# One product per head in half of the array's rows, in place of one block-diagonal product per pair of heads

**Trace summary.** One profiled execution on the slowest core, in us unless ns is written; L12 is line 12 of the kernel. 1 busy time (PEld: TensorE's weight loads), 2 busy tenths in 40 slices (PEclk: granted clock), 3 DMA queues, 4 the chain that ended last, 5 costly groups with the idle time before them and its releaser, 6 DMA issues.

```text
span 669.1 us, 11763 instructions
## 1 busy us (share of the span) xinstructions
PE 572.7 (86%) x3510; PEld 431.7 (65%) x3510; DVE 364.5 (54%) x956; ACT 251.9 (38%) x633; POOL 272.8 (41%) x246
## 2 busy tenths in 40 slices
PE   2999999999999999628878688969999999999640
PEld 2888888888888888624445356747666666666430
DVE  5223313330333133567888559856767766676178
ACT  2532342234224322167676343314444343443300
POOL 2780121021102100047776115556777776767400
PEclk9999999999999999957999799979999999999855
DMA  8289220002000000083310010017888788886183
GB/s 281 64 327 316 79 67 31 30 18 77 0 0 0 0 0 0 0 228 102 103 54 1 0 64 0 1 51 227 260 245 249 248 255 243 243 257 208 53 322 121
DMA packets 43570, 80.77 MB, mean 121 GB/s; under 512 B 5899, under 2 KB 19445, under 8 KB 43541
## 3 DMA queue, kind: packets, MB, share of 16 engines
q1 hardware_dynamic: 37397, 68.34, 32.3%
q0 software_dynamic: 6144, 12.08, 6.2%
HBM read 65.18 MB, written 15.73 MB: 121 GB/s over the span
## 4 chain that ended last, share of the span: by engine, by line
PE 63%; DVE 18%; issue 7%; ACT 4%; DMA 3%; SPq 2%; POOL 1%; DVEq 1%; POOLq 0%; ACTq 0%
PE ps L1172 24%; PE ps L1439 8%; PE ps L1459 5%; PE ps L1203 4%; PE ps L1216 4%; PE ps L1420 4%; DVE ohs L1061 4%; PE ps L1326 3%; DVE ysum L1144 3%; DVE aT_lo L860 2%; PE ps L1225 2%; PE ps L1379 2%; ACT aT_hi L600 2%; PE ps L1313 1%; DVE mx L933 1%
## 5 line engine op out<-in xcount | busy, mean ns | idle before, releaser
L434 POOL TENSOR_TENSOR w_lo<-w_raw,w_hi 128x1024 fp32r<-128x1024 f32 x16 | 38.0, 2382 | 170.8 <-ACT w_hi L588 170.8
L1439 PE MATMUL ps<-wgu_s,xeT 128*96 128x352 f32 x256 | 90.6, 477 | 0.4 <-DVE xeT L1087 0.4
L541 POOL DMA_INDIRECT xe<-h_rows,src_now x64 | 68.5, 1070 | 40.3 <-DVE dst_f L1079 28.8
L549 POOL DMA_INDIRECT y_rows<-oe,dst_now x64 | 65.6, 1026 | 23.4 <-issue 16.8
L1459 PE MATMUL ps<-wd_s,heT 96*96 96x256 f32 x256 | 65.8, 380 | 0.0
L1061 DVE TENSOR_TENSOR ohs<-slot_of,iota_c 128x768 bf16<-128x768 bf16 x65 | 61.9, 952 | 0.0
L1172 PE MATMUL ps<-w_hi,xT_hi 128*128 128x512 f32 x128 | 53.6, 419 | 0.0
L837 DVE COPY kv_s<-ps 64x260 f32<-64x260 f32 x32 | 13.6, 426 | 67.4 <-PE ps L1203 67.2
L1172 PE MATMUL ps<-w_hi,xT_lo 128*128 128x512 f32 x128 | 50.3, 393 | 0.0
L1172 PE MATMUL ps<-w_lo,xT_hi 128*128 128x512 f32 x128 | 50.0, 391 | 0.0
L1439 PEld LDWEIGHTS ps<-wgu_s,xeT 128*96 128x96 f32 x256 | 37.8, 166 | 18.7 <-issue 1.7
(11 more groups left out here) (177 smaller groups left out, 1319.5 us busy)
## 6 DMA issues: line engine op xcount, KB each, us to landing
wgu_s<-in_wgu SPq DMA_DIRECT2D x64, 352.0 KB, 4.1
wd_s<-in_wd SPq DMA_DIRECT2D x64, 176.0 KB
y_rows<-zeros SPq DMA_DIRECT2D x16, 384.0 KB, 5.9
y_t<-y_rows SPq DMA_DIRECT2D x8, 768.0 KB, 4.7
k_raw<-in_ctx SPq DMA_DIRECT2D x24, 128.0 KB, 2.4
q_raw<-q_rows SPq DMA_DIRECT2D x24, 128.0 KB, 2.7
w_raw<-in_wq SPq DMA_DIRECT2D x4, 512.0 KB, 5.6
w_raw<-in_wk SPq DMA_DIRECT2D x4, 512.0 KB, 3.9
```

The costliest lines, as they stand in the source:

```text
L434: pool.tensor_tensor(w_lo[:, part, :], w_raw[:, part, :], w_hi[:, part, :].bitcast(F32), ALU.subtract).then_inc(s["w_lo_ready"], 1)
L541: pool.indirect_dma_start(xe[:, i, :], None, h_rows, bass.IndirectOffsetOnAxis(ap=src_now[:, i:i + 1], axis=0), bounds_check=bound, oob_is ...
L549: pool.indirect_dma_start(y_rows, bass.IndirectOffsetOnAxis(ap=dst_now[:, i:i + 1], axis=0), oe[:, i, :], None, bounds_check=bound, oob_is ...
L1439: ins = pe.matmul(ps[0:CAP, i % 2, 0:2 * M], xeT[:, i % 2, k, :], wgu_s[:, i % RING, k * 2 * M:(k + 1) * 2 * M], start=(k == 0), stop=(k = ...
```

**Starting point.**

| what | before |
|---|---|
| three runs | 666.42, 666.91 and 670.67 us, median 666.91 us |
| span of the profiled execution (no time of its own beside it) | 669.1 us |
| TensorE busy, whole span | 572.7 us (86%) |
| TensorE busy, 20 to 295 us (linear attention) | 256.59 of 275.00 us |
| its granted clock there | 0.98 |
| VectorE, ScalarE busy there | 90.04 us, 93.48 us |

**Computes.**

```python
q = relu(proj(Wq)); k = relu(proj(Wk)); v = proj(Wv)      # (b, 32, 256, 64)
kv = einsum('bhsd,bhse->bhde', k, v)
qkv = einsum('bhsd,bhde->bhse', q, kv)
normalizer = einsum('bhsd,bhd->bhs', q, k.sum(axis=2))
out = qkv / clip(normalizer, 1e-06, None)[..., None]
return out.transpose(0, 2, 1, 3).reshape(b, s, INNER) @ Wo + bo
```

**Modification.**

`kv_s` loses its zero blocks: the block of the even head of a pair lies in partitions 0 to 63, that of the odd head in partitions 64 to 127. `heads` makes two products per pair, each with 64 partitions of the queries and of `kv_s`, and 65 columns. The even heads go to the bank `HO`, the odd heads to `HO + 1` (before, pairs 0 and 1 went to the first, pairs 2 and 3 to the second). `norm_heads` writes its results back in the order of the heads. A memset of `kv_s` goes, and the counts that waited for it.

```diff
@@ -162,7 +162,7 @@
         qT = in_attention("qT", [P, PAIRS, T])
         k_s = in_attention("k_s", [P, TB, GROUP])
         v_s = in_attention("v_s", [P, TB, 2 * PAIRS, HEAD + 1])
-        kv_s = in_attention("kv_s", [P, PAIRS, 2, HEAD + 1])
+        kv_s = in_attention("kv_s", [P, PAIRS, HEAD + 1])
         rn = in_attention("rn", [P, 2 * PAIRS])
         a_s = in_attention("a_s", [P, TB, 2 * PAIRS, HEAD])
         aT_hi = in_attention("aT_hi", [P, PAIRS, S], F32R)
...
@@ -426,7 +426,6 @@
             pool.memset(ones_row[:, :], 1.0).then_inc(s["consts"], 1)
             pool.memset(eps_t[:, :], EPS).then_inc(s["consts"], 1)
             pool.memset(v_s[:, :, :, HEAD:HEAD + 1], 1.0).then_inc(s["consts"], 1)
-            pool.memset(kv_s[:, :, :, :], 0.0).then_inc(s["consts"], 1)
             def split(g, part):
...
@@ -834,7 +833,7 @@
                 kv = ps[:, KV:KV + 2, :].rearrange("p a (c n) -> p (a c) n", c=2)
                 for h in range(2):
                     r = slice(h * HEAD, (h + 1) * HEAD)
-                    ins = nc.vector.tensor_copy(kv_s[r, :, h, :], kv[r, :, h * (HEAD + 1):(h + 1) * (HEAD + 1)])
+                    ins = nc.vector.tensor_copy(kv_s[r, :, :], kv[r, :, h * (HEAD + 1):(h + 1) * (HEAD + 1)])
                 ins.then_inc(s["kv_laid"], 1)
             def norm_heads(N, t):
...
@@ -849,7 +848,7 @@
                 at_least(dve, s["aT_made"], n - TB + 1)
                 for c in range(2):
-                    ins = nc.vector.scalar_tensor_tensor(out=a_s[:, t, c * PAIRS:(c + 1) * PAIRS, :],
+                    ins = nc.vector.scalar_tensor_tensor(out=a_s[:, t, :, :].rearrange("p (h c) n -> p c h n", c=2)[:, c],
                                                          in0=inverse[:, c].broadcast_to([P, PAIRS, HEAD]), scalar=1.0 / FLOOR,
                                                          in1=ho[:, c, :, 0:HEAD], op0=ALU.min, op1=ALU.mult)
                 ins.then_inc(s["heads_normed"], 1)
...
@@ -1212,9 +1211,10 @@
                 at_least(pe, s["heads_normed"], N * TB + t)
                 for p in range(PAIRS):
-                    w = 2 * (HEAD + 1)
-                    ins = pe.matmul(ps[:, HO + p // 2, (p % 2) * w:(p % 2 + 1) * w], qT[:, p, (b * TB + t) * P:(b * TB + t + 1) * P],
-                                    kv_s[:, p, :, :].rearrange("p a n -> p (a n)"), start=True, stop=True)
+                    for h in range(2):
+                        r = slice(h * HEAD, (h + 1) * HEAD)
+                        ins = pe.matmul(ps[:, HO + h, p * (HEAD + 1):(p + 1) * (HEAD + 1)],
+                                        qT[r, p, (b * TB + t) * P:(b * TB + t + 1) * P], kv_s[r, p, :], start=True, stop=True)
                 ins.then_inc(s["heads_made"], 1)
             def transpose_heads(N, t):
```

More of the change, by code:

```diff
@@ L588, in split @@
                 nc.scalar.copy(w_hi[:, part, :], w_raw[:, part, :]).then_inc(s["w_hi_ready"], 1)
-            act.wait_ge(s["consts"], 5)
+            act.wait_ge(s["consts"], 4)
             root(1, range(TILES // 2))
@@ L1001, in _ @@
             groups = iota_e[:, 0:NG].rearrange("p (a n) -> p a n", a=1).broadcast_to([P, TILES, NG])
-            dve.wait_ge(s["consts"], 17)
+            dve.wait_ge(s["consts"], 16)
             for n in range(TOPG):
@@ L1158, in transpose_rows @@
                     ins.then_inc(s["xT_made"], 1)
-            pe.wait_ge(s["consts"], 5)
+            pe.wait_ge(s["consts"], 4)
             pe.wait_ge(s["bo_loaded"], 16)
@@ L1397, in _ @@
             pe.wait_ge(s["mask_ready"], 1)
-            pe.wait_ge(s["consts"], 17)
+            pe.wait_ge(s["consts"], 16)
             for j in range(TILES):
```

**Predicted.** The prediction took TensorE to set the pace where the change acts. With the work inside a call even, it added 9.6 us of drains (32 x 0.3) to 667 us, giving about 676 us, range 655 to 698.

**Effect.** The changed kernel took 679.17 us (median of 4 runs, 678.58 to 680.73), the kernel before 667.47 us (median of 4 runs, 666.42 to 670.67). The medians are 11.7 us apart.

What follows compares the result with a forecast made beforehand.

Steps and rivals of the forecast that it cites:

- half the columns save nothing: In `heads`, 65 columns for 130 give no gain by themselves, as a 128-column load of about 190 ns sets the step.
- The estimate of 0.119 us: Step per record in `heads`, taken from the gate product's 3.8 us for 32 records with 64 columns behind each load.
- the halves work side by side, in pairs: In `heads`, the two row halves overlap: 8 steps of 0.119 us, 0.95 us a call, no gain; assumed, shown by no row.
- the prediction's case without overlap: Halves in `heads` run one after the other: 16 x 0.119 = 1.90 us a call, 31 us more, 698 us.
- going into the halved array and out of it costs 0.15 us each: Drain where TensorE changes between whole and halved array, twice per call of `heads`: 32 x 0.3 = 9.6 us more.
- what a call loses counts almost in full: TensorE's chain from head products to projections and back has hardly a gap, so a call's gain or loss reaches the total.
- VectorE's copies and scalings stay the same: VectorE copies and scales the same elements as before; the memset that goes lies in the start-up.
- The strongest way to the other side: Loads of the two halves in `heads` overlap so well that a call takes 0.45 us: 15 us go, 652 us.

**Why the prediction was right, and where it was off.**

The prediction was 676 us, with a chance of 0.48 for slower by over 1%, and 679.17 us were measured (ratio 1.0154). The main cause of the measured outcome: each of the 32 calls of `heads` pays for going from the whole array to the halved one and back, 0.34 us in the median call and 9.8 us over all calls by the starts in the trace (8.2 us of it on the ways in and out themselves), while the work inside gains nothing. Adding a single product of 64 rows to the old kernel, 32 times, cost 11.1 us more than adding the same product with all 128 rows.

- That half the columns save nothing, since the load of 128 stationary columns sets the step: right. With two products of all rows and 65 columns per pair the step stayed at 0.11 us, the same as with 130 columns. The estimate of 0.119 us, taken from the gate product, was a little high.
- That the halves work side by side, in pairs: right, though assumed and not read from a row, and this alone kept the loss small. Their loads start 6 to 7 ns apart and a pair steps every 0.11 us. With both products of a pair on all rows, so that nothing could overlap, the kernel took 698.33 us, 19.2 us more than the changed one, though it doesn't pay the way into the halved array; the prediction's case without overlap was 698 us. The Trainium skill, TensorEngine Tiling (Array Packing), Key Properties, says that tiles can load and multiply in parallel; the traces agree, with those 6 to 7 ns.
- That going into the halved array and out of it costs 0.15 us each, 0.30 us a call and 9.6 us in all: close in the sum, which was in part luck, and off in the split. The prediction took the size from a record's duration (274 ns less a step of 0.12 us), which holds nothing of such a change. In the median call the trace has 93 ns more on the way in, 175 ns more on the way out, and 75 ns more between a first product and what follows it (54 ns inside `heads`, 21 ns in the projection behind), which fits a first load that is no longer hidden: 0.343 us for 0.30 us. Over all calls it is 9.8 us, 0.31 us a call, because 14 calls of the kernel before lost some 60 ns to a wait for VectorE that the changed kernel doesn't pay. The load of `heads` now starts 0.32 us behind the start of the projection's last product, where before, in the calls without that wait, it started at most 0.10 us behind it. The Trainium skill, TensorEngine Tiling (Array Packing), Key Properties, says that a change of tiling mode drains TensorE; the trace agrees, with those 0.32 us.
- That what a call loses counts almost in full: right. The calls lost 9.8 us and the stage ended 9.7 us later. The medians of whole executions lie 11.7 us apart; the 2 us that remain are found in no step of the trace, and the runs of the kernel before alone differ by 4 us.
- That VectorE's copies and scalings stay the same: right; the scaling took 0.418 us a piece for 0.419 us, the copy 0.426 us in both kernels.
- The strongest way to the other side, that a pair costs only half of two old records and the kernel 652 us: it did not come about. Overlap gave just about the doubled count back (838 ns from first to last product for 784 ns). The block-diagonal product already did two heads in one load; split in two, there are twice as many loads, and two halves in parallel only make up for that.

**What to carry to other kernels.**

Count loads before columns: where the step of a product is set by its load, halving the moving columns buys nothing, and a block-diagonal product with zeros costs no more than two halves side by side. A short block of products in part of the rows, set between products on all rows, also pays its way in and out; here 0.34 us in the median for a block of 0.84 us, so such blocks should be few and long, or the work around them should be tiled alike (neither was tried here). And when the engine in question is the one that sets the pace, look in the timeline where its next load starts: a load that no longer starts under the product before shows such a switch, even if the list of waits says only "issue".

**What the runs showed that was not expected.**

The order of the halves matters less than thought. With the four heads of one half first and then the four of the other, a call took 1.33 us from first to last start instead of 0.84 us, but not the 1.62 us of the call with two products per pair on all rows, in which nothing overlaps. The first five records started 0.11 us apart (the first step took 0.16 us), the next seven mostly 0.055 us apart (the first of them after 6 ns, the second after 106 ns), the last four 0.11 us apart again, though the first eight records of the program lie in one half. The likeliest reading is that records of the second half started ahead of the last ones of the first: eight records of one half and eight of the other, each with a first step of 0.16 us and then 0.11 us apart, the second row beginning 6 ns behind the fifth record of the first, give just these starts. But the trace doesn't name the half of a record, and no run varied the number of products per half.

The Trainium skill, TensorE: Matmul & The Clock Gate, section Why this matters for your kernels, gives at most 4 ns between the starts of products in different row groups. The trace here differs, with 6 to 7 ns, which changes nothing in the sum.
